# Two transformer layers on one core: experts' products interleaved with the second layer's attention, heads in groups of three

## The edit

Heads go in groups of three (six groups, the last with one head) instead of four by four, with keys laid out head by head. Token products fill a bank with two groups (468 columns), 12 banks a unit instead of 16; key products are 11 instead of 12 and pass up to 117 rows. The denominators come out of the value products as extra columns of the values. Layer 0 uses three token banks. The experts get their own banks (`fun`, shared with the key products in turn, and `ysum`) and buffers, so their jobs stand among layer 1's attention jobs, in written lists per engine. Pool makes the rounded high part of each Gelu row, VectorE the low part. The key stack's first transfers are split between two queues, the maxima's rows are moved by Pool's queue, and products of ones with ones are put at the head of some jobs. Buffers that are not alive together share space.

```diff
-G, HG = 4, 4
-NC = 3
-HR, HLAG = 6, 4
+G, HG = 6, 3
+HEADS = [3, 3, 3, 3, 3, 1]
+PR = 117
+KEYS = [(g, c) for c in range(2) for g in range(4)] + [(4, 0), (5, 0), (4, 1)]
+PAIRS = [(0, 1), (2, 3), (4, 5)]
+HF = HR = 4
...
+    (1, "PE"): """
...
+        key.1.8 key.1.9 key.1.10 max.2 pva.1 x1.0 pvb.1 key.2.0 key.2.1 key.2.2 tok.3.0 w1.0 tok.3.1 on.1 tok.3.2 tok.3.3 tok.3.4 w1.1 w1.2 w1.3 tok.3.5
...
+        key.3.0 key.3.1 w2.10 w2.11 w2.12 w2.13 w2.14 key.3.2 key.3.3 w2.15 key.3.4 lg.1 key.3.5 ot.2 w1.17 w1.18 w1.19 w1.20 w1.21 w1.22 w2.16
...
+    (1, "ACT"): """
...
+        key.2.6 key.2.7 key.2.8 key.2.9 key.2.10 w1.7 w1.8 w1.9 w1.10 pvb.2 pva.2 max.3 x1.1 w1.11 w1.12 w1.13 w1.14 w1.15 w1.16 key.3.0 key.3.1
...
+FILL = (
+    {("gate", 11, 0): 2, ("gate", 7, 0): 11, ("key", 1, 5): 2, ("key", 2, 6): 8, ("key", 3, 2): 2, ("q", 0, 0): 1, ("tok", 0, 0): 7, ("tok", 0, 4): 1,
+     ("tok", 0, 9): 8, ("tok", 1, 0): 2, ("tok", 2, 9): 6, ("tok", 3, 0): 3, ("vr0", 3, 0): 5, ("wo", 3, 0): 1, ("xt", 2, 0): 3},
+    {("down", 1, 0): 7, ("max", 3, 0): 2, ("tok", 0, 0): 6, ("tok", 0, 4): 8, ("tok", 1, 4): 2, ("w1", 25, 0): 1, ("w1", 48, 0): 1, ("w1", 51, 0): 1,
+     ("xt", 1, 0): 10},
+)
...
-        key = [ps(f"ps_key{i}") for i in range(2)]
-        acc = [ps(f"ps_acc{i}") for i in range(2)]
-        m0 = ps("ps_m0")
-        m1 = ps("ps_m1")
+        fun = [ps(f"ps_fun{i}") for i in range(2)]
+        misc = [ps(f"ps_misc{i}") for i in range(2)]
+        pv = ps("ps_pv")
+        ysum = ps("ps_y")
+        tokens = (tok + [ysum], tok)
...
+                if job == "w1":
+                    pool.wait_ge(q["gelu_ready"], b + 1)
+                    if b >= HR:
+                        pool.wait_ge(q["w2_done"], b - HR + 1)
+                    nc.gpsimd.tensor_copy(hh[:, b % HR, :], hf[:, b % HF, :]).then_inc(q["h_hi"], 1)
...
-                    nc.vector.tensor_copy(hh[:, n % HR, :], hf[:, n % HR, :]).then_inc(q["h_split"], 1)
-                    dve.wait_ge(q["h_split"], 2 * n + 1)
-                    nc.vector.tensor_tensor(hl[:, n % HR, :], hf[:, n % HR, :], hh[:, n % HR, :].bitcast(F32), ALU.subtract).then_inc(q["h_split"], 1)
+                    if job == "w1":
+                        dve.wait_ge(q["h_hi"], b + 1)
+                        if b >= HR:
+                            dve.wait_ge(q["w2_done"], b - HR + 1)
+                        nc.vector.tensor_tensor(hl[:, b % HR, :], hf[:, b % HF, :], hh[:, b % HR, :].bitcast(F32), ALU.subtract).then_inc(q["h_lo"], 1)
...
+            def filled(bank, L, job, b, part=0):
+
+                n = FILL[L].get((job, b, part), 0)
+                if n:
+                    pe.wait_ge(q["ones_set"], 1)
+                for _ in range(n):
+                    mm(bank[:, 0:128], ones[:, :], ones[:, :], start=True, stop=True)
...
-                        mm(tok[n % 2][:, 0:KG], qst[0:MASKROW + 1, s, g, 128 * t:128 * t + 128], kst[0:MASKROW + 1, b, g, :],
-                           start=True, stop=True).then_inc(q["tok_put"], 1)
+                        for g in PAIRS[pair]:
+                            k0 = sum(COLS[:g])
+                            ins = mm(bank[:, lo:lo + COLS[g]], qst[0:MASKROW + 1, u % 2, g, 128 * t:128 * t + 128], kst[0:MASKROW + 1, b, k0:k0 + COLS[g]],
+                                     start=True, stop=True)
+                            lo += COLS[g]
+                        ins.then_inc(q["tok_put"], 1)
...
+                    if job == "pva":
+                        pe.wait_ge(q["p_ready"], NK * u + NA)
...
+                        for c in range(2):
+                            for g in range(4):
+                                ins = mm(pv[32 * g:32 * g + 32, :], vbd[:, L, b, c, 32 * g:32 * g + 32], p[:, 4 * c + g, :], start=(c == 0), stop=(c == 1))
+                        ins.then_inc(q["pva_put"], 1)
+                    if job == "pvb":
...
+                        mm(bank[0:32, :], vbd[:, L, b, 0, 128:160], p[:, NA, :], start=True, stop=False)
+                        mm(bank[32:64, :], vbd[0:MP, L, b, 0, 160:192], p[0:MP, NA + 1, :], start=True, stop=True)
+                        mm(bank[0:32, :], vbd[:, L, b, 1, 128:160], p[:, NA + 2, :], start=False, stop=True).then_inc(q["pvb_put"], 1)
...
-                for g in range(G):
-                    w = vmask if den else vbd[:, L, b, c, 32 * g:32 * g + 32]
-                    ins = mm(acc[den][32 * g:32 * g + 32, :], w, p[:, G * c + g, :], start=(c == 0), stop=(c == NC - 1))
```

More of the change, by code:

```diff
@@ new lines, with order @@
+FILL = (
[4 more added lines that the diff above has]
+)
+def order(L, engine):
+    jobs = []
+    for job in ORDERS[L, engine].split():
+        name, b, *part = job.split(".")
+        jobs.append((name, int(b), int(part[0]) if part else 0))
+    return jobs
@@ new lines, in misc_banks @@
+def misc_banks():
+    jobs = [("keys", 0, 0)]
+    for L in range(2):
+        for job, b, _ in order(L, "PE"):
+            if job in ("xt", "q", "pvb", "ot", "wo", "max"):
+                jobs.append((job, L, b))
+            elif job == "on":
+                jobs += [("ona", L, b), ("onb", L, b)]
+            elif job in ("wqt", "vr0", "vr", "nt", "x1", "lg", "y"):
+                jobs.append((job, 0, b))
+            elif job == "kt":
+                jobs.append(("keys", 1, 0))
+        jobs.append(("gmax", L, 0))
+        if L == 0:
+            jobs.append(("gmax", 1, 0))
+    jobs = jobs[:jobs.index(("gmax", 1, 0)) + 1] + [j for j in jobs[jobs.index(("gmax", 1, 0)) + 1:] if j[0] != "gmax"]
+    return {job: n % 2 for n, job in enumerate(jobs)}
@@ L60, in build, with act_banks @@
+def act_banks():
+    jobs = []
+    for L in range(2):
+        for job, b, j in order(L, "PE"):
+            if job == "key":
+                jobs.append(("key", B * L + b, j))
+            elif job == "w1":
+                jobs.append(("w1", 0, b))
+    return {job: n % 2 for n, job in enumerate(jobs)}
 def build(nc, a, out):
@@ L63, in sb, with earlier @@
             return ctx.enter_context(nc.sbuf_tensor(name, shape, dt))
+        def earlier(name, shape, dt=F32):
+            with nc.sbuf_tensor(name, shape, dt) as t:
+                return t
         def ps(name):
@@ L256, in build, with key_stack @@
[L256 to L265, removed]
+        def key_stack(queue, g, b0, b1_, landed):
+            cols = slice(sum(COLS[:g]), sum(COLS[:g + 1]))
+            for r, half in enumerate((0, 1, 0)):
+                queue.dma_start(kst[QR * r:QR * r + QR, b0:b1_, cols].bitcast(F32),
+                                kbd[ROW0[g]:ROW0[g] + QR, half, b0:b1_, 0:HEADS[g], :].rearrange("p b h j -> p b (h j)").bitcast(F32)
+                                ).then_inc(landed[g], 16)
@@ new lines, in _ @@
+            for job, b, _ in order(0, "POOL"):
+                if job == "lnstat":
+                    rstd_of(b)
+                if job == "kstack" and b == 0:
+                    pool.wait_ge(q["k_first"], 1)
+                    for g in range(1, G, 2):
+                        key_stack(pool, g, 0, 1, kst_in[0])
+                if job == "kstack" and b == 1:
+                    pool.wait_ge(q["k_split"], 1)
+                    for g in range(G):
+                        key_stack(pool, g, 1, B, kst_in[2])
+                if job == "lnx0":
+                    bias_added(b)
+                    if b == B - 1:
+                        gate_loads()
+                if job == "max":
+                    max_rows(b)
+                if job == "wo":
+                    rstd_of(B + b)
+                if job == "vr" and b == B - 1:
+                    pool.dma_start(w1raw[:, :].rearrange("d (e h) -> d e h", e=E), a["w1"].rearrange("e d h -> d e h")).then_inc(q["w1_in"], 16)
@@ new lines, in _ @@
+            pool.wait_ge(q["extra_ready"], 1)
+            pool.wait_ge(q["key_put"], NK * B)
+            pool.wait_ge(q["krow_in"], 16)
+            for g in range(G):
+                n = HEADS[g]
+                pool.dma_start(kst[MASKROW:MASKROW + 1, :, sum(COLS[:g]):sum(COLS[:g + 1])],
+                               kextra.rearrange("p (b h j) -> p b h j", b=B, h=HG)[:, :, 0:n, :].rearrange("p b h j -> p b (h j)").bitcast(F32R)
+                               ).then_inc(q["krow_in"], 16)
@@ new lines, in attention @@
+                        if b < 2:
+                            act.wait_ge(q["x_ffn"], B)
+                        else:
+                            act.wait_ge(q["w1_put"], NH * (b - 1))
+                            act.wait_ge(q["lg_put"], b - 1)
+                        act.activation(xh1[:, b % 2, :], misc[m_of["x1", 0, b]][:, :], ACT.Copy).then_inc(q["x1_hi"], 1)
+                    if job == "w1":
+                        act.wait_ge(q["w1_put"], b + 1)
+                        if b == 0:
+                            act.wait_ge(q["hq_ready"], B)
+                            act.wait_ge(q["gate_in"], 80)
+                        if b >= HF:
```

(134 more changed lines are left out.)

868 lines of the change are left out of this document (384 added, 484 removed).

## The program it belongs to

```python
x = x + _L0_xattn_ref(_layernorm(x), ctx_768, Wq, bq, Wkv, bkv, Wo, bo)       # 16 heads over 77 positions
x = x + _L0_ffn_ref(_layernorm(x), clip_x, clip_down, w_gate, w_up, w_down)   # fake-quantised SwiGLU, whole-tensor maxima
x = x + _L1_xattn_ref(_layernorm(x), ctx_768, mask, Wq, Wk, Wv, Wo)
x = x + _L1_ffn_ref(_layernorm(x), gate_w, gate_b, rms_w, w1, b1, w2, b2)
...
# _L1_ffn_ref: every expert is computed for every token, and they are summed
h = jax.nn.gelu(jnp.einsum('nd,edh->neh', xf, w1) + b1, approximate=False)    # 8 experts x 256
y = jnp.einsum('neh,ehd->ned', h, w2) + b2
out = (y * norm_g[:, None, None]).sum(axis=1)
```

## Baseline

| what | value |
|---|---|
| time, median of 2 runs (range) | 381.37 us (379.38 to 383.35) |
| the profiled execution: own time / span | 381.51 us / 379.5 us |
| PE busy | 292.4 us (77%) |
| DVE busy | 260.8 us (69%) |
| ACT busy | 156.4 us (41%) |
| POOL busy | 102.7 us (27%) |
| chain that ended last, by engine | PE 54%, DVE 29%, ACT 6%, issue 5%, POOL 4% |
| PE busy in 165 to 190 us, granted clock | 13.69 us of 25, 0.57 |
| PE busy in 275 to 305 us, granted clock | 28.43 us of 30, 1.00 |

### Profiler output for the unedited kernel

The page is one execution under the profiler, slowest core; times in us unless marked ns, Lnnn a source line. Parts: engine busy times, 40 slices in busy tenths (PEclk is TensorE's granted clock), DMA queues, the critical chain, the costliest instruction groups (busy, mean ns, idle before and its releaser), DMA issues.

```text
span 379.5 us, 4809 instructions
## 1 busy us (share of the span) xinstructions
PE 292.4 (77%) x1454; PEld 179.1 (47%) x1455; DVE 260.8 (69%) x690; ACT 156.4 (41%) x253; POOL 102.7 (27%) x115
## 2 busy tenths in 40 slices
PE   2576988888997453245478879897989999999995
PEld 1353534343443220123244344443477778888883
DVE  4667678777283489755967456662386999998883
ACT  3010545354742175312115354545554444454541
POOL 3880380101011498011108001010103660701500
PEclk9997599999999568556557999999999999999999
DMA  8368130300008500303302121000000000000000
GB/s 174 117 165 186 20 80 6 85 9 2 8 2 192 123 0 9 104 0 83 83 4 52 36 52 40 7 2 7 1 2 1 2 0 28 3 28 0 2 29 28
DMA packets 12298, 16.77 MB, mean 44 GB/s; under 512 B 3672, under 2 KB 6824, under 8 KB 12265
## 3 DMA queue, kind: packets, MB, share of 16 engines
q1 hardware_dynamic: 10018, 11.75, 12.8%
q0 software_dynamic: 1856, 4.27, 4.4%
q10 hardware_dynamic: 400, 0.45, 0.6%
HBM read 4.74 MB, written 1.05 MB: 15 GB/s over the span
## 4 chain that ended last, share of the span: by engine, by line
PE 54%; DVE 29%; ACT 6%; issue 5%; POOL 4%; DMA 1%; DVEq 0%; another core or an unknown queue 0%; POOLq 0%; ACTq 0%
PE ps_acc L1122 8%; PE ps_tok L968 6%; DVE mx L668 5%; DVE xn L587 4%; PE ps_acc L1092 4%; PE ps_acc L1094 4%; PE ps_acc L1093 4%; PE ps_key L977 3%; DVE stats L577 2%; PE ps_m L1010 2%; POOL rstd L349 2%; PE ps_tok L1079 2%; DVE axb L874 2%; POOL kst L359 2%; PE ps_tok L1081 2%
## 5 line engine op out<-in xcount | busy, mean ns | idle before, releaser
L668 DVE TENSOR_REDUCE mx<-ps_tok 128x4 f32<-128x312 f32 x128 | 57.3, 475 | 20.8 <-PE ps_tok L968 18.7
L968 PE MATMUL ps_tok<-kst,qst 97*128 97x312 f32 x128 | 54.0, 444 | 22.1 <-DVE mx L668 17.0
L463 ACT ACTIVATE big<-ps_key 104x512 f32<-104x512 f32 x96 | 53.7, 594 | 34.5 <-PE ps_key L977 33.5
L348 POOL TENSOR_SCALAR veps<-mv 128x4 f32<-128x4 f32 x16 | 3.7, 231 | 203.0 <-DVE mv L580 202.9
L968 PEld LDWEIGHTS ps_tok<-kst,qst 97*128 97x128 f32 x128 | 28.4, 228 | 55.5 <-DVE mx L668 34.8
L977 PE MATMUL ps_key<-qst,kst 105*104 105x512 f32 x96 | 43.6, 468 | 4.7 <-DMA qst<-mthl 2.9
L812 DVE TENSOR_TENSOR qst<-big,qst 128x512 fp32r<-128x512 f32 x64 | 44.3, 692 | 2.2
L810 DVE CAST qst<-big 128x512 fp32r<-128x512 f32 x64 | 27.0, 422 | 8.1 <-ACT big L523 7.8
L523 ACT ACTIVATE big<-ps_tok,b 128x512 f32<-128x512 f32 x32 | 22.0, 689 | 24.7 <-PE ps_tok L1081 24.5
L523 ACT ACTIVATE big<-ps_key,b 128x512 f32<-128x512 f32 x32 | 22.0, 691 | 22.7 <-PE ps_key L1081 22.1
L587 DVE TENSOR_SCALAR xn<-x,mv,rstd 128x128 f32<-128x128 f32 x64 | 20.1, 378 | 10.4 <-POOL rstd L349 10.1
(11 more groups left out here) (193 smaller groups left out, 540.4 us busy)
## 6 DMA issues: line engine op xcount, KB each, us to landing
qst<-qhi SPq DMA_DIRECT2D x64, 64.0 KB, 2.0
qst<-qlo SPq DMA_DIRECT2D x32, 64.0 KB, 2.0
w1f<-in_w POOLq DMA_DIRECT2D x2, 1024.0 KB, 9.2
kst<-rbuf SPq DMA_DIRECT2D x12, 156.0 KB, 5.2
kst<-rbuf POOLq DMA_DIRECT2D x12, 117.0 KB, 4.5
x<-in_x SPq DMA_DIRECT2D x4, 256.0 KB, 8.3
out<-xn SPq DMA_DIRECT2D x4, 256.0 KB, 2.0
qst<-mthl SPq DMA_DIRECT2D x32, 16.0 KB
```

The costliest lines, as they stand in the source:

```text
L463: act.activation(p[:, j, :], key[n % 2][0:PR, :], ACT.Exp, scale=SCALE).then_inc(q["p_ready"], 1)
L668: nc.vector.tensor_reduce(mx[:, u % 2, t, g, 0, :], tok[n % 2][:, 0:KG].rearrange("p (j h) -> p h j", h=HG), AX.X, ALU.max).then_inc(q["to ...
L968: mm(tok[n % 2][:, 0:KG], qst[0:MASKROW + 1, s, g, 128 * t:128 * t + 128], kst[0:MASKROW + 1, b, g, :], start=True, stop=True).then_inc(q[ ...
```

## On the chip

Slower: a run takes 3.4% more time than it did.

The changed kernel took 393.85 us (median of 11 runs, 392.26 to 398.74) against 381.21 us (median of 10): 1.034 times as long, 95% interval 1.031 to 1.038. The forecast was 352 us. The profiled execution took 395.59 us, with a span of 393.8 us against 379.5 us.

What follows compares the result with a forecast made beforehand. TensorE was taken to bound the end: first expert input at 225.5 us, then 92 of experts, 24 of attention, about 5 of logits and output transposes, about 6 for the last output, together 352 us; 8 in 10 between 337 and 370.

Steps and rivals of the forecast that it cites:

- The first expert input comes at 225.5 instead of 238.5 us, as five units lose 3 us of denominators each: Before the first expert input's transpose (238.45 us): five units' denominators, 15 us, lie there; 13 taken as gained, giving 225.5.
- TensorE, full, has 92 us of experts and 35 us of the rest after that point: After the first expert input: 92 us experts, 24 remaining attention, about 5 logits and output transposes, about 6 last output's way out.
- TensorE stays full: From the first expert input on: TensorE taken as full, with 64 expert steps of six products making 92 us.
- Pool's slow powers and the four buffers: Risk in the expert steps: rounding moves to Pool, which holds the gates' slow powers, with four buffers instead of six; unpriced.
- Experts may start while units 1 to 3 still run: Layer 1: experts start during units 1 to 3; remaining attention put at 31 us, less 7 of denominators: 24.
- The added filler products lie where TensorE waits: Added filler products: claimed to lie where TensorE waits; no time was given for them.
- The rival on the other side: Expert steps paced at 2.0 us instead of 1.44 by ScalarE, Pool, VectorE: 36 us more, end at 388; slower had chance 0.06.
- narrower token products that cost more than their columns: Attention's token products, part of the 388 us rival: narrower ones cost more than their columns; no separate size or chance.
- The seven table loads: ScalarE in the new order: seven changes between Exp and Gelu, each a 1.28 us table load, but ScalarE has room.

## Looking back

### Why the prediction was wrong

**The main cause.** Two parts of the change slowed it. Heads in groups of three sum the score products over 73 and 79 rows instead of 97 and 105, and with them TensorE's clock fell to its lower level, 1.2 GHz, for stretches of layer 1's attention (granted clock 0.66 from 200 to 240 us, 0.96 before); and the rounding of the Gelu rows stands on Pool, where it waits behind other work and slows VectorE's subtraction. With 24 empty rows added in layer 1 the changed kernel took 387.7 us instead of 393.9, with the rounding on VectorE 385.9, and with both 378.6, just below the 381 us of the kernel before. The clock's part was shown from the other side too: the kernel before, its score products summed over 73 and 79 rows, with their number, order and width as they were, took 391.8 us, with a granted clock of 0.74 from 200 to 240 us instead of 0.96. (Its values differ too, as the rows left out carry the mask and the maxima.)

These two causes are 15.2 of the 41.9 us between the forecast and the measured time. The other 26.6 us are gain that the forecast counted and that did not come even with both put right: the first expert input then came at 230.6 us instead of the forecast 225.5, and 146.2 us followed instead of 127. TensorE was busy for 135.2 of these 146.2 us, where the forecast had given it 121 us of work (92 for the experts, 24 for the rest of the attention, 5 for logits and output transposes); the kernel before was busy 131.1 us from its first expert input on. So the forecast took 10 us of work away from TensorE behind that point, and that run had 4 us more of it instead. About 2 us more lie in the sum itself: it adds up times within the span and calls the end the kernel's time, which is 2 us longer (381.51 against 379.5 before).

**"The first expert input comes at 225.5 instead of 238.5 us, as five units lose 3 us of denominators each": wrong by 13 us.** The term itself was about right, if the whole gain of a unit is put down to it. In layer 0 the three units after the first took 49.4 us instead of 57.3 (from the first to the last addition of an attention output, 72.95 to 122.34 and 68.61 to 125.95), 2.6 us a unit. But it was given back: 4.3 us at the start, where the chain of the changed kernel runs through more than 20 issues of the SyncE queue, 0.71 us each, and a wait of 8.42 us for the last landing; 1.9 us between the last attention output and the rounding of the hidden rows (31.5 instead of 29.6 us); and 1.8 us from there to the first expert input, with a granted clock of 0.65 in that stretch, 0.73 before. With the 24 rows added and the rounding on VectorE the first expert input came 7.9 us earlier, at 230.6 us; the 5 us that remain are about what the start cost. The start was not tested by itself. These chain rows of the kernel after show it (start us, us, what):

```profile
10.25 0.88 SPq L340
...
25.57 0.71 SPq L370
...
33.72 8.42 DMA qst<-qlo
```

The forecast took every duration over at the clock that the rows of before had, 1.00, and asked nothing of what the regrouped products would do to it. That is the step that failed first.

**"TensorE, full, has 92 us of experts and 35 us of the rest after that point": 155.2 us came instead of 127.** Counting from each product's start to the next one's, the 384 expert products held TensorE for 109.6 us, against 94.9 in the kernel before; the rest of the way took 45.6 us. The premise "TensorE stays full" failed: a w2 step waited for VectorE, VectorE for Pool's rounding (34.3 us in all), and Pool was busy with the powers (5.6 us each, four times). The forecast named Pool's slow powers and the four buffers as a risk and gave them no price in its sum. Undoing the rounding alone was worth 8.0 us, shortening the powers to an eighth 3.4 us, at the edge of what the intervals show. With the rounding on VectorE and the 24 rows added, the expert products still held TensorE for 102.9 us and the rest took some 43. Part of that is the mixing itself: with the rounding on VectorE and no rows added they held it for 102.8 us mixed in and for 96.4 us put behind the attention. By what it costs them that was not tested.

**"Experts may start while units 1 to 3 still run": right as a mechanism.** With the experts put behind the attention the changed kernel took 423.6 us, 29.7 us more. The mixing hides most of Pool's delays: rounding on Pool cost 30.5 us with the experts behind (423.6 against 393.1) and 8.0 us with them mixed in. With the rounding on VectorE the mixing is worth 7.2 us (385.9 against 393.1). The forecast had 14 us less after the first expert input, 7 of them for the denominators, so about 7 for the mixing. That the size came out is in part luck: from the first expert input on, the granted clock was 0.97 with the experts mixed in and 0.90 with them behind, so some of the 7.2 us is clock, of which the forecast had nothing; how much was not parted. Little was to be had, because before TensorE was already busy 26.65 us of 30 in the attention and 34.95 of 35 in the experts.

**"The added filler products lie where TensorE waits": no effect was measured.** Without them the kernel took 395.6 us, the same within its interval, at a lower mean clock (0.811 against 0.849).

**The rival on the other side** had the right kind of cause, a hand-over from ScalarE over Pool to VectorE that paces an expert step at 2.0 us, but at 36 us it was far too dear (8.0 us measured), and it had no clock in it. Its other half, narrower token products that cost more than their columns, did not come: at the full clock products of 234 columns start 0.11 us apart (at 248.60 us), the expert products of 512 columns 0.23. The seven table loads came, at 1.28 us each; what they cost was not tested.

### What to carry to other kernels

When a change regroups products, look at the granted clock of the stretch after it before looking at waits: here a TensorE that was busy 37.7 of 40 us got through fewer products than one busy 34.1, at a clock of 0.66 instead of 0.96. Fewer summed rows were no saving by themselves: at the full clock the median token product of the kernel before took 0.38 us with 97 rows and 0.38 us with 73. Here 24 rows of zeros against ones bought 6 us. Before forecasting that a full engine will be done earlier, add up its work from a trace, from the same point on: here the forecast had 121 us, the kernel before 131.1. A slow engine that has long operations in its queue (Pool's powers of 5.6 us) is a poor place for a link in the chain that feeds the bottleneck every 1.5 us, even if its busy share is low (45% here).

### What the runs showed of the hardware that was not expected

With fewer summed rows the granted clock was lower. Order, number and width of the products unchanged, 73 and 79 rows instead of 97 and 105 took it from 0.96 to 0.74 (200 to 240 us) and from 1.00 to 0.83 (240 to 270 us); in the changed kernel 97 and 103 rows took it from 0.66 to 0.91 in the first of these stretches, though the added rows were zeros on one side. TensorE was busy 34 to 38 us of the 40 in all four. With the rows dropped the values differ too, as the maxima are not subtracted; with the rows added the scores are the same. Rows alone do not set the clock: in layer 0 of the kernel before the same rows were dropped, and it was 0.96 instead of 1.00 from 75 to 120 us, and 0.90 instead of 0.91 from 40 to 75. Which part of TensorE's work the clock follows was not found out.

VectorE's subtraction, 128 x 512 with both inputs in SBUF, took 0.68 us beside an idle Pool and up to 1.12 us beside Pool's rounding (mean 0.857 against 0.692 with the rounding on VectorE), and Pool's rounding 0.62 us alone and up to 1.14 us beside it. The Trainium skill, "SBUF — State Buffer", section "SBUF: two separate sides", states that VectorE and GpSimd share a port pair that one of them holds for a whole instruction, also for a VectorE instruction with two SBUF inputs against a GpSimd one that reads SBUF. The durations agree with it in direction, as each of the two grew by some 0.5 us beside the other; the port itself does not show in a trace.
